# Moving three ScalarE evictions and one VectorE step of a software-pipelined local-attention stack

### Which function is being tuned?

```python
x = x + 0.5 * stack(layernorm(x))
x = x + causal_attention(layernorm(x))       # 16 heads of 64
x = x + 0.5 * stack(layernorm(x))            # the same weights

def layer(x, ...):                           # 2 of them in a stack
    h = shift_token(x)
    q, k, v = split(h @ wqkv, 3)             # 8 heads of 64
    q, k = rotary_xpos(l2norm(q) * qs, l2norm(k) * ksc)
    x = x + local_attention(q, k, v) @ wo    # window 64, looks one window back
    h = layernorm(shift_token(x)) * lg + lb
    a, g = split(h @ w1 + b1, 2)
    return x + (a * gelu(g)) @ w2 + b2
```

### What was edited?

On ScalarE, `square` is moved ahead of `q_out` and `k_out`, and `z_out` is taken out of the slot. On VectorE, `rotate_cos` is moved ahead of `add_attention` and `hidden_stats`, and `z_out` comes in as a `tensor_copy` at the end of the slot; in `k` = 3 it stands between the second and the third gate. TensorE's and GpSimd's orders, the buffers and the semaphores' counts stay.

```diff
@@ act_stack
-                def z_out(v):
-                    act.wait_ge(S["z_turned"], U + v + 1)
-                    sc.copy(z_t[:, :, :], ps_z[:, :].rearrange("p (j t) -> p j t", j=PAIRS))\
-                      .then_inc(S["z_ready"], 1)
...
+                if unit(s):
+                    square()
                 if unit(s - 2):
                     q_out(s - 2)
                     k_out(s - 2)
-                if unit(s):
-                    square()
                 if unit(s - 3):
                     p_out(s - 3)
...
-                if unit(s - 3):
-                    z_out(s - 3)
                 if wide:
                     gelu(i - 2, 2)
@@ dve_stack
+                def z_out(u):
+                    dve.wait_ge(S["z_turned"], U + u + 1)
+                    v.tensor_copy(z_t[:, :, :], ps_z[:, :].rearrange("p (j t) -> p j t", j=PAIRS))\
+                     .then_inc(S["z_ready"], 1)
...
                     invert(s - 3)
+                if unit(s):
+                    rotate_cos()
                 if unit(s - 4):
                     add_attention(s - 4)
                 if k == 0 and tile(i - 2):
                     hidden_stats(i - 2)
                 if unit(s):
-                    rotate_cos()
                     rotate_sin()
...
                 if k == 3 and tile(i - 2):
-                    for j in range(HC):
-                        gate(i - 2, j)
+                    gate(i - 2, 0)
+                    gate(i - 2, 1)
+                if unit(s - 3):
+                    z_out(s - 3)
+                if k == 3 and tile(i - 2):
+                    gate(i - 2, 2)
```

### Where does the old version spend its time?

One profiled execution on the slowest core, in us unless ns is written; L12 is line 12 of the kernel. 1 busy time (PEld: TensorE's weight loads), 2 busy tenths in 40 slices (PEclk: granted clock), 3 DMA queues, 4 the chain that ended last, 5 costly groups with the idle time before them and its releaser, 6 DMA issues.

```text
span 2952.9 us, 70309 instructions
## 1 busy us (share of the span) xinstructions
PE 2550.9 (86%) x27016; PEld 2025.4 (69%) x27016; DVE 1888.0 (64%) x3236; ACT 1765.8 (60%) x4949; POOL 1178.3 (40%) x732
## 2 busy tenths in 40 slices
PE   4888888888859998999989998999878888888885
PEld 3676766676647776777767776777667676676764
DVE  5667666666556665666656665666567676666663
ACT  3676777767635554555545554555466767776773
POOL 6877767676430000000010000000198776766761
PEclk7999999999979999999999999999999999999998
DMA  4111111111010000000000000000011111111111
GB/s 119 30 30 29 28 30 27 34 27 30 20 41 9 7 4 6 12 8 7 1 13 8 7 4 13 9 7 4 1 25 29 30 26 30 27 33 29 28 30 34
DMA packets 81798, 65.28 MB, mean 22 GB/s; under 512 B 38983, under 2 KB 64371, under 8 KB 81523
## 3 DMA queue, kind: packets, MB, share of 16 engines
q1 hardware_dynamic: 81523, 61.57, 8.6%
HBM read 10.17 MB, written 2.10 MB: 4 GB/s over the span
## 4 chain that ended last, share of the span: by engine, by line
PE 58%; ACT 14%; issue 12%; DVE 12%; DMA 1%; SPq 1%; POOL 0%; DVEq 0%; POOLq 0%; ACTq 0%
PE ps_z L893 8%; PE ps_qk L860 7%; ACT probs L492 6%; PE ps_v L879 4%; PE ps_z L289 4%; PE ps_z L339 3%; PE ps_w L918 3%; PE ps_s L316 3%; PE ps_w L909 2%; PE ps_qk L245 2%; DVE ca_nmax L1214 2%; PE ps_w L923 2%; PE ps_t L879 2%; PE ps_v L245 2%; DVE t L648 2%
## 5 line engine op out<-in xcount | busy, mean ns | idle before, releaser
L492 ACT ACTIVATE probs<-ps_s,nmax 128x128 f32<-128x128 f32 x1024 | 359.8, 380 | 112.7 <-DVE nmax L671 112.0
L768 POOL TENSOR_TENSOR rn<-ss,minus_half 128x16 f32<-128x16 f32 x128 | 373.6, 2918 | 67.9 <-DVE ss L660 63.4
L762 POOL TENSOR_TENSOR t<-t 128x1024 f32<-128x1024 f32 x128 | 303.3, 2370 | 173.6 <-DVE t L648 173.6
L1053 ACT COPY ca_pt<-ps_t 128x128 f32<-128x128 f32 (+3 forms) x384 | 163.2, 425 | 332.0 <-PE ps_t L879 331.8
L893 PE MATMUL ps_z<-ca_pt,va 128*64 128x128 f32 x4608 | 307.2, 278 | 0.0
L860 PE MATMUL ps_qk<-qm 64*128 64x512 f32 (+2 forms) x1152 | 278.1, 367 | 5.8 <-ACT ca_p L1077 5.8
L860 PE MATMUL ps_s<-qm 64*128 64x512 f32 (+2 forms) x1152 | 277.9, 367 | 0.0
L893 PEld LDWEIGHTS ps_z<-ca_pt,va 128*64 128x64 f32 x4608 | 246.3, 136 | 42.2 <-issue 37.5
L1303 POOL TENSOR_SCALAR xn<-x,ca_mv,ca_rstd 128x128 f32<-128x128 f32 x32 | 24.9, 793 | 619.4 <-PE ps_qk L934 619.3
L1077 ACT ACTIVATE ca_p<-ps_qk,ca_nmax 128x128 f32<-128x128 f32 (+7 forms) x256 | 189.9, 742 | 114.4 <-DVE ca_nmax L1214 111.5
L1171 DVE COPY ca_pt<-ps_v 128x512 f32<-128x512 f32 (+3 forms) x384 | 236.8, 617 | 31.9 <-PE ps_v L879 29.4
(11 more groups left out here) (194 smaller groups left out, 6946.8 us busy)
## 6 DMA issues: line engine op xcount, KB each, us to landing
v_mix<-v_cur SPq DMA_DIRECT2D x248, 128.0 KB, 2.3
m_cur<-m_sb SPq DMA_DIRECT2D x32, 256.0 KB, 2.5
h<-y SPq DMA_DIRECT2D x32, 128.0 KB
h<-y SPq DMA_DIRECT2D x32, 127.0 KB
result<-x SPq DMA_DIRECT2D x4, 512.0 KB, 4.2
x<-in_x_in SPq DMA_DIRECT2D x4, 448.0 KB, 7.0
cos_t<-in_rot_cos SPq DMA_DIRECT2D x2, 512.0 KB, 5.6
sin_t<-in_rot_sin SPq DMA_DIRECT2D x2, 512.0 KB, 6.0
```

The costliest lines, as they stand in the source:

```text
L492: e = sc.activation(probs[:, h, :], ps_s[:, P * h:P * h + P], ACT.Exp, bias=nmax[:, v % 2, h:h + 1], accum_out=rsum[:, v % 2, h:h + 1])
L762: g.tensor_tensor(t1[:, s % 2, :, :, :], t1[:, s % 2, :, :, :], t2[:, :, :, :], ALU.add)\
L768: g.tensor_tensor(rn[:, :], ss[:, :], minus_half[:, :], ALU.pow).then_inc(S["powered"], 1)
L1053: sc.copy(ca_pt[:, i % 2, h, GROUP * g:k1, :], ps_t[:, 0:P * (k1 - GROUP * g)])\
```

### How fast was the old version?

| | |
|---|---|
| time, median of 3 runs | 2954.12 us (2951.55 to 2954.7) |
| the profiled execution's own time | 2954.9 us |
| its span | 2952.9 us |
| PE busy | 2550.9 us (86%) |
| DVE (VectorE) busy | 1888.0 us (64%) |
| ACT (ScalarE) busy | 1765.8 us (60%) |
| POOL (GpSimd) busy | 1178.3 us (40%) |
| chain that ended last | PE 58%, ACT 14%, issue 12%, DVE 12% |

### What happened to the run time?

About level: a run takes 0.41% less time than it did.

The changed kernel takes 2942.53 us (median of 6 runs, 2939.1 to 2944.28) against 2954.41 us before (6 runs, 2951.55 to 2958.43): ratio 0.9959, 95% interval 0.9947 to 0.997. It is 11.9 us faster; 31 were forecast.

The account below looks back on a forecast made before the run. No engine is full; a slot is a loop of waits, bound by whichever ends last. 0.8 us a tile, about 23 us over 28 tiles, plus about 8 in four tiles ahead: 2954 less 31 is 2923 us, range 2899 to 2946.

Parts of the forecast that it names:

- The gain in k = 3: In k = 3 slots exponentials wait for copies of the turned probabilities, not the row maximum: 1.05 us gained.
- The late copies: q and k copies, behind the square, end some 0.4 us later; k = 2 loses 0.2 to 0.3 us.
- The step that failed: k = 0: Next slot waits for the feed-forward add behind a clamp held up while GpSimd works: 0.45 us lost to 0.7 won.
- the four tiles ahead: Four tiles ahead of the feed-forward part: about 8 us won, as k = 0 and 1 gain there as well.
- The way to lose that the prediction named: z copy on VectorE held by GpSimd: project-out waits 2 us more per k = 1 slot, about 2990 us; slower: 0.07.

### Why the gain came out at little more than a third of the forecast

**The main cause.** Putting the square ahead of the q and k copies makes the scores late in three of four slots, and pays in only one. In the k = 3 slot the exponentials, which waited for the row maximum, now start 0.96 us after the first copy of the turned probabilities instead of 2.47 us: 1.51 us won. But the copies come later, and with them scores, turning and everything behind. Measured from one slot's first copy of the turned probabilities on ScalarE to the next slot's, named by the later one, this is 0.36 us lost in k = 2, the same 0.36 in k = 3, and 0.44 in k = 0 (where 1.07 of the 1.51 us arrive). That leaves 0.37 us a tile, 47.65 to 47.28 us, or 28 x 0.37 = 10.4 us in the 28 tiles with a feed-forward part, where 23 were forecast. With q and k copied first again in k = 2 alone, that slot went from 10.75 to 9.84 us and the kernel from 2942.5 to 2926.9 us. With q and k first in k = 0 and 1 too (and cos in its old place outside k = 3), k = 0 went from 13.66 to 13.23 us and the kernel to 2913.8 us. With the square first in k = 3 alone, cos kept ahead of the attention add, and the statistics at the head of VectorE's k = 0 slot, the kernel took 2899.3 us.

**The gain in k = 3: right.** The prediction gave 1.05 us from one slot's exponentials to the next; measured by the copies of v that follow them, 9.38 us became 8.22, 1.16 us less. Its picture of what then ends last, the copies of the probabilities in place of the maximum, is what the trace shows.

**The late copies: right in two slots, missed in a third.** The prediction said that the copies end some 0.4 us later. It charged 0.2 to 0.3 us for that in k = 2 (0.36 by the copies of v, 11.42 to 11.78), and its 1.05 us for k = 3 has the late copies in it already. In k = 1 it expected no loss from them, and there was none between the copies of probabilities, 11.13 and 11.11 us. What it did not charge is k = 0, where they delay the values and all that TensorE does behind them.

**The step that failed: k = 0.** The prediction let the next slot wait for the feed-forward add behind a clamp held up while GpSimd works, and put this between 0.45 us lost and 0.7 won, so about 0.1 won. The clamp did get longer, 1.77 to 2.37 us, but it did not end last: with the statistics put ahead of the cos rotation it took 0.17 us, and the kernel 2944.4 us; with the clamp put behind the add the kernel took 2941.5 us, both as the change itself. It came close, for the turning of q behind the add was done 0.1 us before the q copy could start behind the square. What ended last was TensorE's own order: the values of k = 0, late by the late copies, then the narrow matmul, the turning of z and the projection for k = 1, and the square behind that. From v copy to v copy, k = 0 and k = 1 together became 0.43 us longer (15.41 and 11.44 us before, 14.71 and 12.57 after), the bad end of the range instead of its middle, and by another path than the one named. Against the middle that is about 0.55 us a tile, 15 us over 28 tiles. The prediction's terms at their middles add up to 0.93 us a tile, of which it counted 0.8, so 12.6 us of the forecast (23 less 10.4) are missing here. The clamp is a real wait in another kernel: with the square first in k = 3 alone, taking the statistics (and cos in k = 0 to 2) back to their old place cost 14.6 us (2899.3 to 2913.8), since the early copies let the add end last.

**The second step that failed: the four tiles ahead.** The prediction put about 8 us more into the four tiles ahead of the feed-forward part, two in each pass, because k = 0 and 1 would gain there as well. In the profiled executions they lost 5.6 us: from the first square of a pass to the fifth copy of probabilities the first pass took 80.5 us instead of 81.0, and the second 71.0 instead of 64.8. Of the second pass's loss 4.5 us come before its first such copy (25.8 to 30.4 us). There TensorE's granted clock was 0.61 on the mean instead of 0.77, and the same 125 instructions kept it busy for 20.3 us instead of 16.7. With the z copy alone moved this stretch took 25.2 us, with the square alone 27.1 us; why the clock falls when both are moved was not tried.

**The whole account.** In the profiled executions, besides these 5.6 us lost, the 28 tiles won 13.9 us. That is more than 28 times the 0.37 us of a usual tile because the first of them in each pass won 2.3 us; the tiles that lost the clock nearly cancel, four in each kernel. The end of a pass, behind the last projected unit, won 4.5 us in each pass (33.8 to 29.4), which the prediction does not name. The causal attention, which the change does not touch, took 1253.1 instead of 1249.3 us from its first exponentials to its last; over all eleven kernels here it took 1243.6 to 1253.2 us, and why was not tried. Together this is 13.4 us, the difference of the two spans (2952.9 and 2939.5). That the time lies inside the stated 2899 to 2946 us is in part luck: the uncounted gain at the ends of the passes made up for the loss in the tiles ahead.

**The clamp and the z copy on VectorE.** The change's clamp started at 497.46 us and ended at 499.83; GpSimd's addition ran from 497.44 to 499.81. The Trainium skill, SBUF — State Buffer, section "SBUF: two separate sides", says that VectorE, in a two-port mode or with two SBUF inputs, and GpSimd share one pair of ports under an exclusive lock, which the one that starts first holds for a whole instruction; the trace agrees, the clamp started 0.02 us after the addition and ended 0.02 us after it. In which mode the clamp ran, no run shows. The way to lose that the prediction named, a z copy held in the same manner, did not happen: the copy at 500.35 us took 0.68 us although GpSimd worked from 499.92 to 502.84 us, and all 128 z copies took 0.66 to 0.69 us. The Trainium skill, VectorE: DVE Perf Modes, section "Why PSUM operands drop a tier", says that the two-port mode needs both SBUF read ports and PSUM has one VectorE read port; a copy out of PSUM that isn't held agrees with that.

**What the halves are worth.** The z copy moved alone brought the kernel to 2941.8 us, as fast as the whole change, although its k = 2 and k = 3 are each 0.9 us shorter than the change's; in 14 of the 28 tiles it lost about 1.6 us in k = 0 to TensorE's clock. With six unread matmuls added to keep TensorE busy there, it took 2909.8 us. The square moved alone made the kernel slower, 3047.2 us. So the change's gain needs the z copy off ScalarE; the square's new place pays in k = 3 alone. There, beside the z copy on VectorE, it makes a tile 46.00 us long, against 46.61 us with the square nowhere first and TensorE kept busy. The times of these two, 2913.8 and 2909.8 us, do not show that gain: the causal attention took 1251.7 us in the first and 1243.6 us in the second.

### What carries over to other kernels?

Reordering an engine that stands in several loops makes one of its products earlier and another later: before charging a delay once, follow the late one through every slot, and let each slot have its own order (here, with the statistics moved too, 43 us over one order for all). Where a wait on one engine looks long, ask what the others have finished at that time; here the clamp's 2.37 us were hidden by a projection and the square behind it, and shortening them gave nothing while the q copy stood behind that square. Measure a loop at a place that every slot passes, not at an operation whose wait has moved.

### What did the runs show of the hardware?

The granted clock of TensorE decided the two experiments with the z copy alone moved. There TensorE stood idle for 2.36 us in k = 3, and 0.5 us after it resumed the granted clock fell to a mean of 0.61 over 4.4 us, between its two levels of 1.2 and 2.4 GHz and so mostly at the lower; the tile grew by about 1.6 us. Six useless matmuls in that gap left 0.98 us of idle and took the kernel from 2941.8 to 2909.8 us, 25 of these 32 us in the stack passes; the same six where the idle was 0.80 us gave nothing (2899.3 and 2901.5 us).

The length of one idle does not tell by itself whether the clock falls. In that kernel four idles of 2.37 to 2.39 us were followed by a projection at the full 0.40 us a matmul. In the kernel before, four idles of 2.29 to 2.31 us were followed by 0.63 us a matmul, and its k = 0 took 16.2 us instead of 14.7 only these four times in two passes. The changed kernel idles there for 0.80 us and kept the clock at this place; it lost it four times elsewhere, in k = 3 slots of 12.9 to 13.2 us instead of 11.77.
